# Four shared-expert tasks dealt among the routed ones, and a wait per gather, in an attention and mixture-of-experts layer

## The chip, the cores and the metric

One core of one Trainium2 chip runs the whole layer in one launch. The metric is device microseconds of that core. The kernel before was timed in three runs.

## The reference, cut to what matters

Two batches (B = 2) of 1024 tokens with 256 features pass through causal attention (16 heads of 128) and then through a mixture of experts (32 experts of width 128, 8 chosen per token, and one shared expert of width 256 that every token passes):

```
x = x + attention(layernorm(x))
h = layernorm(x)
scores = sigmoid(h @ router.T)                   # 32 experts in 8 groups of 4
keep the 4 best groups, choose the 8 best experts of them per token (scores + bias)
coeff = 2.5 * scores of the chosen / their sum
out = sum over chosen experts e of coeff[e] * (silu(h @ gate[e].T) * (h @ up[e].T)) @ down[e].T
shared = (silu(h @ shared_gate.T) * (h @ shared_up.T)) @ shared_down.T
x = x + out + shared
```

## The kernel before, in words

**Attention** runs first, in pairs of heads; the two batches follow each other. Every fp32 operand is split into a high and a low part, and a product is three matmuls (`three`, lines 773 to 775). The routing of batch 0 is woven into the attention of batch 1, and its token rows are scattered into a table in DRAM (`xs[0]`), sorted by expert, before attention ends. The routing of batch 1 is not done by then: its steps (`after_attention`, line 130) are inserted between the first 36 steps of the expert stage.

**The expert stage** is a list of 112 tasks (`TASKS`, line 100): 8 shared tasks of batch 0 (one for each 128 tokens), 48 routed tasks of batch 0, 48 routed tasks of batch 1, 8 shared tasks of batch 1. A routed task is two tiles of 128 sorted rows; a tile belongs to one expert, and an expert has at least one tile (the first threshold in `thr`, line 641, is -1), so the first eight experts of a batch may pass in four tasks. What a task does has four parts, each named by a letter in an order that all engines walk: A is gate and up (`gate_up`, line 922, 24 matmuls), then silu on ScalarE (L1158) and the product on VectorE (L1516); B transposes the result (L979); C is down (`down`, line 982, L998) and what takes its output: ScalarE copies a routed one into a buffer to be stored (L1176), VectorE adds a shared one to `acc` (L1525). E exists for routed tasks alone and prepares rows: four transposes on TensorE (L967), a copy on ScalarE (L1183), a subtraction on VectorE (L1528). Step n of the order (`step_items`, line 123) is A of task n + 2, E of task n + 4, B of task n + 1, C of task n.

**Weights** lie split in DRAM (`ws`). SP loads them into a ring of eight slots, 512 KB and 128 KB for an expert (L518, L519). The load of expert e waits until the last tile of expert e - 8 is done (`until_done`, line 521); `relay` (line 504) waits until expert e - 1 has landed, raises `s_w`, on which TensorE waits ahead of A, and only then goes on to the next load, so that two loads are under way at most. The two halves of the shared expert are loaded into ring slots 6 and 7 ahead of everything else; so experts 6 and 7 wait until all shared tasks of batch 0 are done. Batch 1 takes the experts in reverse order, so that eight of them are in the ring already: its ninth expert is the first to be loaded, and waits for the tiles of its first. At the end the shared halves are loaded once more (`again`, line 509).

**Rows** come and go by ScalarE's queue: one 512 KB load for two tasks (L1135), one 512 KB store for two tasks (L1150). **POOL** issues indirect DMAs of 128 rows: 64 scatters of batch 1 (L670), two behind each of the tasks 15 to 46, and then 128 gathers (L741) of the results, two behind each of the tasks 47 to 110 (`behind_task`, line 733). Ahead of the eight gathers of one choice k, POOL reads one number (`need`, L753) and turns it into the waits for the stored results (L756): the largest slot that any token of the batch has as choice k. The gathers land in 64 buffers; those from number 24 on lie where the tokens of batch 0 (`xT_hi`, `xT_lo`) lay, which the shared tasks of batch 0 read. The gathered rows are added to `acc` by VectorE (L1538), and in the last eight steps by TensorE as well (L1069). The tail (from task 104) is the eight shared tasks of batch 1 with these sums between them.

Of the kernel before, what the change touches and what calls it, by code (L numbers as in the profile page):

```python
# [12 lines left out]
P = 128  # L13
# [86 lines left out]
TASKS = [("s", 0, NT), ("m", 0, PT), ("m", 1, PT), ("s", 1, NT)]  # L100
# [6 lines left out]
YQ, XQ, GATHERS = 4, 4, 64  # L107
# [3 lines left out]
def task(g):  # L111

    for what, b, n in TASKS:
        if g < n:
            return what, b, g
        g -= n


def is_rows(g):
    return NT <= g < NT + B * PT  # L120
# [155 lines left out]
def build(nc, ctx, x, w_a, w_b, w_o, router, bias, experts, out):  # L276
# [42 lines left out]
    number_int = sb("number_int", [1, TILES], mybir.dt.int32)[:, :]  # L319
    number, owner = sb("number", [1, TILES]), sb("owner", [1, TILES])  # L320
    need = [sb(f"need{b}", [1, TOPK], mybir.dt.int32) for b in range(B)]
# [40 lines left out]
    later = sb("later", [P, 6 * D])  # L362
# [5 lines left out]
    yg += [t[:, n * D:(n + 1) * D] for t, count in ((later, 6), (below_ring, 12), (raw_a, 4)) for n in range(count)]  # L368
# [16 lines left out]
    worst_of = [w[0:1, P + 80:P + 80 + TOPK] for w in sheet]  # L385
# [36 lines left out]
    s_y, s_y_out, s_y_add = sem("y"), sem("y_out"), sem("y_add")  # L422
    s_ys = [sem(f"ys{n}") for n in range(YQ)]
# [19 lines left out]

    def y_done(b, t):

        return 2 * NT + b * TILES + t
# [4 lines left out]
    def _(sp):  # L451
# [52 lines left out]
        def relay(idx):  # L504

            sp.wait_ge(s_ring[(idx - 2) % RING], 32 * (idx // RING) + 32)
            sp.sem_inc(s_w, 1)

        def again(place):

            slot = (-1 - place) % RING
            loads = sum((idx - 2) % RING == slot for idx in range(2 + E))
            sp.wait_ge(s_ring[slot], 32 * (loads + place // RING))
            sp.sem_inc(s_w, 1)
# [11 lines left out]
        for idx in range(2 + E):  # L526
            if idx == 0:
                sp.wait_ge(s_tables, 1)
            elif idx == 2:
                relay(1)  # L530
                sp.wait_ge(s_pv, PV0 + NP * TRS)
            elif RING <= idx < RING + 2:
                sp.wait_ge(s_y, y_done(0, 0))
            elif idx >= RING + 2:
                until_done(0, idx - 2 - RING)
            load((idx - 2) % RING, E + idx if idx < 2 else idx - 2)
            if idx not in (0, 2):
                relay(idx - 1)
        relay(2 + E - 1)

        for place in range(RING, E):
            if place == RING:
                sp.wait_ge(s_tables, 2)
            until_done(1, E - 1 - (place - RING))
            load((-1 - place) % RING, E - 1 - place)
            if place > RING:
                again(place - 1)
# [18 lines left out]
    def _(pool):  # L566
# [166 lines left out]
        def behind_task(g):  # L733

            pool.wait_ge(s_y, 2 * g + 2)
# [31 lines left out]
    def _(pe):  # L767
# [154 lines left out]
        def gate_up(g):  # L922


            what, b, i = task(g)
# [3 lines left out]
            if what == "s":  # L929
                if i == 0:  # L930
# [726 lines left out]
```

## Time and profile before

| what | us |
|---|---|
| three runs | 1412.75, 1414.63, 1419.43; median 1414.63 |
| the profiled execution: its own time | 1411.63 |
| span of its trace, first to last instruction | 1409.8 |
| mean granted TensorE clock | 0.988 |

All times of the trace count from the start of the span. The profiled execution's own time holds 1.8 us that lie outside the span. The expert stage begins at about 1011 and lasts to the end. In the rows, a line such as L998 is a line of the kernel; an engine with q behind it (POOLq, SPq) is its queue; what stands in brackets is how long the engine was idle before the instruction and what ended that.

### The profile page before, as it was taken

What the parts mean: (1) busy time and instruction counts of PE and PEld (TensorE: products, weight loads), DVE (VectorE), ACT (ScalarE), POOL (GpSimd) and SP (SyncE); (2) the same over time, 40 slices, a digit from 0 to 9 for tenths busy, and PEclk for the clock granted to TensorE, in tenths of its full rate; (3) what the DMA queues carried; (4) which work ended last, traced back from release to release, by engine and by line L of the source; (5) the groups of instructions that cost most, each with busy time, mean ns of one, the idle gap of its engine ahead of it and who ended that gap; (6) DMA issues with size and microseconds to landing.
All of it is one profiled execution on the core that took longest, in us unless ns stands there. A gap on an engine that the chain in (4) does not pass through costs nothing.

```text
span 1409.8 us, 28575 instructions
## 1 busy us (share of the span) xinstructions
PE 1331.8 (94%) x8578; PEld 1173.0 (83%) x8578; DVE 906.3 (64%) x1875; ACT 722.7 (51%) x1688; POOL 572.3 (41%) x587
## 2 busy tenths in 40 slices
PE   5999999999999899999899999999889997899887
PEld 4888888888888788887788888888778897788886
DVE  5667666666667868687876666666676632255535
ACT  2655555555555555554455555555345554455443
POOL 5545535355132223213053645531003664465464
PEclk9999999999999999999999999999999999999999
DMA  3253553535533000000011211020538998999953
GB/s 117 83 172 112 184 168 123 171 105 187 164 120 108 12 20 16 19 12 20 12 45 47 67 37 65 24 86 0 172 111 291 394 354 287 300 391 386 329 172 110
DMA packets 128822, 197.29 MB, mean 140 GB/s; under 512 B 10464, under 2 KB 100064, under 8 KB 128736
## 3 DMA queue, kind: packets, MB, share of 16 engines
q1 hardware_dynamic: 65328, 111.35, 23.6%
q10 hardware_dynamic: 51120, 51.26, 10.8%
q0 software_dynamic: 12288, 33.57, 7.0%
q8 instruction: 50, 0.82, 0.2%
q14 instruction: 36, 0.29, 0.1%
HBM read 109.10 MB, written 87.03 MB: 139 GB/s over the span
## 4 chain that ended last, share of the span: by engine, by line
PE 84%; DVE 6%; issue 3%; ACT 3%; DMA 1%; another core or an unknown queue 1%; ACTq 0%; SPq 0%; POOL 0%; POOLq 0%; DVEq 0%
PE ps_s L773 9%; PE ps_t L832 8%; PE ps_s L775 8%; PE ps_s L774 8%; PE ps_x L773 6%; PE ps_x L774 6%; PE ps_x L775 6%; PE ps_z L773 5%; PE ps_z L775 5%; PE ps_z L774 5%; PE ps_t L998 3%; PE ps_z L998 3%; PE ps_s L967 2%; PE ps_t L773 2%; PE ps_t L774 2%
## 5 line engine op out<-in xcount | busy, mean ns | idle before, releaser
L1108 ACT ACTIVATE prob<-ps_s,neg_max 128x128 f32<-128x128 f32 (+7 forms) x256 | 189.6, 742 | 256.1 <-DVE neg_max L1304 250.0
L1319 DVE TENSOR_TENSOR pT_lo<-ps_t,pT_hi 128x512 fp32r<-128x512 f32 (+2 forms) x320 | 189.6, 604 | 104.8 <-ACT pT_hi L1124 98.6
L1124 ACT ACTIVATE pT_hi<-ps_t 128x512 fp32r<-128x512 f32 (+2 forms) x320 | 161.5, 533 | 94.6 <-PE ps_t L832 92.0
L1304 DVE TENSOR_REDUCE neg_max<-ps_s 128x1 f32<-128x128 f32 (+7 forms) x256 | 187.1, 749 | 13.6 <-PE ps_s L775 8.5
L670 POOL DMA_INDIRECT xs<-xn,slots x128 | 127.5, 996 | 132.9 <-PE ps_z L998 57.5
L832 PE MATMUL ps_t<-ident,prob 128*128 128x128 f32 x1152 | 170.7, 274 | 9.1 <-ACT prob L1108 3.9
L832 PEld LDWEIGHTS ps_t<-ident,prob 128*128 128x128 f32 x1152 | 136.8, 140 | 32.6 <-DVE pT_lo L1319 5.7
L773 PE MATMUL ps_s<-k_hi,q_hi 128*128 128x512 f32 (+2 forms) x384 | 154.7, 403 | 0.0
L1516 DVE TENSOR_TENSOR h<-sg,ps_s 128x256 f32<-128x256 f32 x112 | 47.0, 419 | 162.9 <-ACT sg L1158 133.2
L773 PE MATMUL ps_s<-ring,a_hi 128*128 x384 | 126.0, 328 | 15.1 <-issue 7.3
L775 PE MATMUL ps_s<-k_hi,q_lo 128*128 128x512 f32 (+2 forms) x384 | 133.7, 348 | 0.0
L774 PE MATMUL ps_s<-k_lo,q_hi 128*128 128x512 f32 (+2 forms) x384 | 132.7, 346 | 0.0
L585 POOL TENSOR_TENSOR a_hi<-raw_a,zero 128x512 fp32r<-128x512 f32 x32 | 33.4, 1042 | 243.3 <-PE ps_x L775 158.3
L773 PE MATMUL ps_z<-pT_hi,v_hi 128*128 128x512 f32 (+2 forms) x320 | 121.8, 381 | 0.5 <-DVE pT_lo L1319 0.5
L1158 ACT ACTIVATE sg<-ps_s 128x256 f32<-128x256 f32 x112 | 43.7, 390 | 146.1 <-PE ps_s L775 83.3
L775 PE MATMUL ps_z<-pT_hi,v_lo 128*128 128x512 f32 (+2 forms) x320 | 115.4, 361 | 0.0
L774 PE MATMUL ps_z<-pT_lo,v_hi 128*128 128x512 f32 (+2 forms) x320 | 115.3, 360 | 0.0
L774 PE MATMUL ps_s<-ring,a_hi 128*128 x384 | 109.8, 286 | 1.0 <-issue 0.9
L775 PE MATMUL ps_s<-ring,a_lo 128*128 x384 | 109.1, 284 | 1.0 <-issue 1.0
L1334 DVE SCALAR_TENSOR_TENSOR acc<-ps_t,inv_sum,acc 128x256 f32<-128x256 f32 x256 | 108.3, 475 | 0.3 <-PE ps_t L775 0.3
L773 PEld LDWEIGHTS ps_s<-ring,a_hi 128*128 128x128 f32 x384 | 74.3, 193 | 26.3 <-issue 24.0
L585 POOL TENSOR_TENSOR o_hi<-raw_o,zero 128x256 fp32r<-128x256 f32 x32 | 20.7, 648 | 167.5 <-PE ps_z L775 166.9
(302 smaller groups left out, 3688.6 us busy)
## 6 DMA issues: line engine op xcount, KB each, us to landing
ring<-ws SPq DMA_DIRECT2D x60, 512.0 KB
xs<-taken SPq DMA_DIRECT2D x16, 1536.0 KB, 9.7
xq<-xs ACTq DMA_DIRECT2D x48, 512.0 KB
xs<-yq ACTq DMA_DIRECT2D x48, 512.0 KB
ws<-split_to SPq DMA_DIRECT2D x34, 512.0 KB, 3.1
raw<-experts_dram SPq DMA_DIRECT2D x34, 256.0 KB, 3.4
raw_a<-w_a_dram SPq DMA_DIRECT2D x15, 512.0 KB, 4.5
ring_down<-experts_dram SPq DMA_DIRECT2D x60, 128.0 KB
```

Of the source, the lines that this page charges most:

```text
L585: pool.tensor_tensor(hi, src, zero[:, 0:1].to_broadcast([P, src.shape[-1]]), ALU.add).then_inc(s_pool, 1)
L670: pool.indirect_dma_start(xs[b], bass.IndirectOffsetOnAxis(ap=slots[b][:, t, k:k + 1], axis=0), xn[:, t, :], None).then_inc(s_xs[b], 16)
L773: pe.matmul(to, w_hi, m_hi, start=start, stop=False, skip_group_check=joins)
L774: pe.matmul(to, w_hi, m_lo, start=False, stop=False, skip_group_check=joins)
L775: return pe.matmul(to, w_lo, m_hi, start=False, stop=stop, skip_group_check=joins)
L832: last = pe.transpose(bank[:, j * P:(j + 1) * P], prob[c][:, j, n * P:(n + 1) * P], ident[:, :])
L998: last = pe.matmul(to, hT[g % 2][:, at], downs[g][j], start=what == "m" or j == 0, stop=what == "m" or j == 1)
L1108: act.activation(prob[c][:, j, 0:width(r)], ps_s[r % 2][:, 0:width(r)], ACT.Exp, bias=neg_max[:, r:r + 1], accum_out=row_sum[:, c, j:j + 1 ...
L1124: act.activation(to, ps_t[m % 2][:, j * P:], ACT.Copy).then_inc(s_hi, 1)
L1304: dve.tensor_reduce(neg_max[:, r:r + 1], ps_s[r % 2][:, 0:width(r)], AX.X, ALU.max, negate=True).then_inc(s_max, 1)
L1319: dve.tensor_tensor(lo, ps_t[m % 2][:, j * P:], hi.bitcast(F32), ALU.subtract).then_inc(s_bank_free, 1)
L1334: last = dve.scalar_tensor_tensor(to, ps_t[m % 2][:, j * D:(j + 1) * D], inv_sum[:, c, q:q + 1], to, ALU.mult, ALU.add)
```

## The change

The task list becomes: 4 shared tasks of batch 0, then the routed tasks with one shared task of batch 0 behind each of the routed tasks 26, 34, 42 and 50 (counted over both batches), then the 8 shared tasks of batch 1. The number of tasks stays 112; the last routed task stays at place 103. The pacing of scatters and gathers still counts places in the list. A semaphore of its own counts shared tasks, and the shared expert gets a place of its own in SBUF (made from the padding below the ring), so that its two halves are loaded once, experts 6 and 7 wait for nothing at the start, and the reload at the end is gone. The gather buffers become 60. `need` becomes 64 numbers a batch: each gather reads the largest slot of its own choice and its own 128 tokens and turns it into four waits, where this was done for each eighth gather.

```diff
-TASKS = [("s", 0, NT), ("m", 0, PT), ("m", 1, PT), ("s", 1, NT)]
+LEAD, DEALT_BEHIND = 4, (26, 34, 42, 50)
+NSH = SI // I
...
-YQ, XQ, GATHERS = 4, 4, 64
+YQ, XQ, GATHERS = 4, 4, 60
...
+def dealt():
+    shared = [("s", 0, i) for i in range(NT)]
+    result = shared[:LEAD]
+    del shared[:LEAD]
+    for u in range(B * PT):
+        result.append(("m", *divmod(u, PT)))
+        if u in DEALT_BEHIND:
+            result.append(shared.pop(0))
+    return result + shared + [("s", 1, i) for i in range(NT)]
+TASKS = dealt()
...
-    need = [sb(f"need{b}", [1, TOPK], mybir.dt.int32) for b in range(B)]
+    need = [sb(f"need{b}", [1, NT * TOPK], mybir.dt.int32) for b in range(B)]
...
-    below_ring = sb("below_ring", [P, 12 * D])
     ring_cols = sb("ring", [P, RING * WC], F32R)
+    above_ring = sb("above_ring", [P, 4 * D])
+    shared_gu = [sb(f"shared_gu{n}", [P, 2 * GU], F32R)[:, :] for n in range(NSH)]
+    shared_down = [sb(f"shared_down{n}", [P, D])[:, :] for n in range(NSH)]
...
-        for idx in range(2 + E):
-            if idx == 0:
-                sp.wait_ge(s_tables, 1)
-            elif idx == 2:
-                relay(1)
-                sp.wait_ge(s_pv, PV0 + NP * TRS)
-            elif RING <= idx < RING + 2:
-                sp.wait_ge(s_y, y_done(0, 0))
-            elif idx >= RING + 2:
-                until_done(0, idx - 2 - RING)
-            load((idx - 2) % RING, E + idx if idx < 2 else idx - 2)
-            if idx not in (0, 2):
-                relay(idx - 1)
+        sp.wait_ge(s_tables, 1)
+        for n in range(NSH):
+            sp.dma_start(shared_gu[n].bitcast(F32), ws[E + n]).then_inc(s_shared, 16)
+            sp.dma_start(shared_down[n], experts[E + n][:, GU:]).then_inc(s_shared, 16)
+        sp.wait_ge(s_pv, PV0 + NP * TRS)
+        for e in range(E):
+            if e >= RING:
+                until_done(0, e - RING)
+            load(e % RING, e)
+            if e > 0:
+                relay(0, e - 1)
...
-        for n in range(2):
-            until_done(1, E - 1 - (E + n - RING))
-            load((-1 - E - n) % RING, E + n)
-            again(E + n - 1)
-        again(E + 1)
...
             for k in range(TOPK):
-                quad = pool.value_load(need[b][0:1, k:k + 1], min_val=0, max_val=TILES * P - 1) >> 9
-                for n in range(YQ):
-                    stored = ((quad + (YQ - n)) >> 2) + b * PT // 2 // YQ
-                    pool.wait_ge(s_ys[n], stored * 16 + YS0)
-                pool.sem_inc(s_need, 1)
                 for t in range(NT):
+                    at = t * TOPK + k
+                    quad = pool.value_load(need[b][0:1, at:at + 1], min_val=0, max_val=TILES * P - 1) >> 9
+                    for n in range(YQ):
+                        stored = ((quad + (YQ - n)) >> 2) + b * PT // 2 // YQ
+                        pool.wait_ge(s_ys[n], stored * 16 + YS0)
+                    pool.sem_inc(s_need, 1)
                     i = b * NT * TOPK + k * NT + t
...
-                act.wait_ge(s_gu, g - 1)
-                act.activation(xs_hi[g % 2], ps_xT[u % 2], ACT.Copy).then_inc(s_xs_hi, 1)
+                act.wait_ge(s_gu, 1 if u < 2 else routed_at(u - 2) + 1)
+                act.activation(xs_hi[u % 2], ps_xT[u % 2], ACT.Copy).then_inc(s_xs_hi, 1)
...
-                    step(dve.tensor_reduce(worst_of[k], worst_row[k].rearrange("p (t k) -> p k t", k=TOPK),
-                                           AX.X, ALU.min))
-                    ready()
-                    dve.tensor_scalar(need[k][:, :], worst_of[k], -1.0, BIG,
+                    dve.tensor_scalar(need[k][:, :], worst_row[k], -1.0, BIG,
                                       ALU.mult, ALU.add).then_inc(s_x_free, 1)
```

## Rows read from the trace of the kernel before

**Rows 1.** The page: DMA, mean busy share of 16 DMA engines, 40 slices.
```profile
DMA  3253553535533000000011211020538998999953
```

**Rows 2.** Windows: busy us (instructions) of each engine, granted clock, DMA share, GB/s.
```profile
core 0: us, PE busy (x) PEld busy (x) DVE busy (x) ACT busy (x) POOL busy (x), PEclk, DMA share, GB/s
1005.00:1060.00 55.00, 47.44 (x315) 41.98 (x314) 38.30 (x123) 22.98 (x48) 1.02 (x1) 0.94 0.47 148
1060.00:1340.00 280.00, 257.11 (x1816) 236.52 (x1815) 133.06 (x265) 142.28 (x331) 152.34 (x154) 0.98 0.98 344
...
1166.00:1178.00 12.00, 6.19 (x36) 5.75 (x37) 1.60 (x3) 2.39 (x6) 3.87 (x5) 0.86 0.98 343
1212.00:1222.00 10.00, 5.15 (x24) 4.64 (x23) 1.18 (x4) 2.14 (x6) 2.47 (x3) 0.73 0.96 314
```

**Rows 3.** Timeline of PE, four waits: start us, us, line, form [idle <-releaser].
```profile
1054.35 0.27 PE L898 MATMUL ps_x<-seen,ones 128*128 128x256 bf16 x1 [2.69 <-DVE seen L1435]
...
1169.41 0.58 PE L773 MATMUL ps_s<-ring,a_hi 128*128 x1 [3.54 <-issue]
...
1176.28 0.39 PE L773 MATMUL ps_s<-ring,a_hi 128*128 x1 [2.40 <-SPq L507]
...
1217.50 0.58 PE L773 MATMUL ps_s<-ring,a_hi 128*128 x1 [4.85 <-SPq L514]
```

**Rows 4.** Timeline of PE: C of tasks 45, 46; 56, 57, 58; 101, 102.
```profile
1164.84 1.03 PE L998 MATMUL ps_z<-ring_down,hT 128*128 x4
...
1172.85 1.03 PE L998 MATMUL ps_t<-ring_down,hT 128*128 x4
...
1208.70 1.03 PE L998 MATMUL ps_t<-ring_down,hT 128*128 x4
...
1211.62 1.03 PE L998 MATMUL ps_z<-ring_down,hT 128*128 x4
...
1221.50 1.91 PE L998 MATMUL ps_t<-ring_down,hT 128*128 x4
...
1366.48 1.03 PE L998 MATMUL ps_z<-ring_down,hT 128*128 x4
...
1368.99 1.03 PE L998 MATMUL ps_t<-ring_down,hT 128*128 x4
```

**Rows 5.** Timeline of PE: one same matmul of A behind each wait at 1169 and 1176.
```profile
1171.07 0.41 PE L774 MATMUL ps_s<-ring,a_hi 128*128 x1
...
1176.87 0.28 PE L774 MATMUL ps_s<-ring,a_hi 128*128 x1
```

**Rows 6.** Timeline of SP: the load of batch 1's ninth expert.
```profile
1210.09 0.33 SPq L518 DMA_DIRECT2D ring<-ws  x1
```

**Rows 7.** Source views of L1528 and L1525, VectorE: ns min/median/max, first and last start.
```profile
L1528 DVE TENSOR_TENSOR a_lo<-ps_s,a_hi x96: 627/692/703, 1035.6 to 1363.3; 128x512 fp32r<-128x512 f32 x96
...
L1525 DVE TENSOR_TENSOR acc<-ps_t,acc x8: 414/418/425, 1018.3 to 1402.1; 128x256 f32<-128x256 f32 x8
```

**Rows 8.** Source views of L753 and L757, POOL's queue: all, two checks by themselves.
```profile
L753 POOLq TENSOR_LOAD <-need x16: 286/296/882, 1180.0 to 1384.7; - x16
...
L753 POOLq TENSOR_LOAD <-need x1: 290/290/290, 1191.0 to 1191.0; - x1
...
L757 POOLq EVENT_SEMAPHORE  x1: 17/17/17, 1192.1 to 1192.1; - x1
...
L753 POOLq TENSOR_LOAD <-need x1: 287/287/287, 1328.0 to 1328.0; - x1
...
L757 POOLq EVENT_SEMAPHORE  x1: 17/17/17, 1336.7 to 1336.7; - x1
```

**Rows 9.** POOL's gathers: source view of L741, one buffer; timeline, two gathers.
```profile
L741 POOL DMA_INDIRECT yg<-xs,slots x48: 943/948/1025, 1182.2 to 1330.3; - x48
...
1193.75 0.94 POOL L741 DMA_INDIRECT yg<-xs,slots  x1 [0.30 <-issue]
...
1402.20 0.95 POOL L741 DMA_INDIRECT xn<-xs,slots  x1 [0.30 <-issue]
```

More of the change, by code:

```diff
@@ L106, with routed_at @@
 ADDS = NT * TOPK + BY_DVE * TOPK
-YQ, XQ, GATHERS = 4, 4, 64
+YQ, XQ, GATHERS = 4, 4, 60
 SCATTER_FROM, GATHER_FROM = 15, 15 + NT * TOPK // 2
[L111 to L116, printed above, removed]
+def dealt():
[8 more added lines that the diff above has]
+TASKS = dealt()
 def is_rows(g):
-    return NT <= g < NT + B * PT
+    return g < NTASK and TASKS[g][0] == "m"
+def routed_at(u):
+    return TASKS.index(("m", *divmod(u, PT)))
 def step_items(n):
@@ L367, in build @@
     yg += [t[:, d, n * D:(n + 1) * D].bitcast(F32) for t in (xT_hi, xT_lo) for d in range(ND) for n in range(S // D)]
-    yg += [t[:, n * D:(n + 1) * D] for t, count in ((later, 6), (below_ring, 12), (raw_a, 4)) for n in range(count)]
+    yg += [t[:, n * D:(n + 1) * D] for t, count in ((later, 4), (above_ring, 4), (raw_a, 4)) for n in range(count)]
     yg += [xn[:, t, :] for t in range(NT)]
@@ L442, in build, with done @@
     X_TOKENS = X0 + X_LAST + count_of(LAST, ("Y", 2 * NC - 1, ND - 1)) + 1
+    def done(g):
+        what, b, i = TASKS[g]
+        return (s_y, 2 * (b * PT + i) + 2) if what == "m" else (s_y_shared, b * NT + i + 1)
     def y_done(b, t):
-        return 2 * NT + b * TILES + t
+        return b * TILES + t
     block = ctx.enter_context(nc.Block())
@@ L502, in _, with relay @@
         pair(NP - 1, PAIRS - 1, None, 0, False)
[L504 to L513, printed above, removed]
+        def relay(b, place):
+            sp.wait_ge(s_ring[place % RING if b == 0 else (-1 - place) % RING],
+                       32 * (place // RING + (1 if b == 0 else E // RING)))
             sp.sem_inc(s_w, 1)
@@ L546, in _ @@
             if place > RING:
-                again(place - 1)
-        for n in range(2):
-            until_done(1, E - 1 - (E + n - RING))
-            load((-1 - E - n) % RING, E + n)
-            again(E + n - 1)
-        again(E + 1)
+                relay(1, place - 1)
+        relay(1, E - 1)
         for n in range(B * NT // 2):
@@ L922, in gate_up @@
         def gate_up(g):
-            what, b, i = task(g)
+            what, b, i = TASKS[g]
             if g < 2:
@@ L929, in gate_up @@
             if what == "s":
-                if i == 0:
-                    pe.wait_ge(s_w, 2 if b == 0 else 2 + E + E - RING + 2)
+                if i == 0 and b == 0:
+                    pe.wait_ge(s_shared, 32 * NSH)
                 if i == 0 and b == 1:
                     pe.wait_ge(s_x_free, X_TOKENS)
-                weights[g] = ring[RING - 2:] if b == 0 else [ring[RING - 1], ring[RING - 2]]
-                downs[g] = ring_down[RING - 2:] if b == 0 else [ring_down[RING - 1], ring_down[RING - 2]]
+                weights[g], downs[g] = shared_gu, shared_down
                 at = slice(b * S + i * P, b * S + (i + 1) * P)
@@ L944, in gate_up @@
                 downs[g] = [down_cols[:, bass.ds(a * D, D)] for a in at]
[L945 to L946 removed]
+                pe.wait_ge(s_w, second + (1 if b == 0 else 1 + E - RING))
+                pe.wait_ge(s_xs_lo, b * PT + i + 1)
                 cuts = [[slice((j * ND + d) * P, (j * ND + d + 1) * P) for d in range(ND)] for j in range(2)]
[L948 removed]
+                rows = [[(xs_hi[i % 2][:, c], xs_lo[i % 2][:, c]) for c in cut] for cut in cuts]
             for j in range(2):
@@ L982, in down @@
         def down(g):
-            what, _, _ = task(g)
+            what, _, _ = TASKS[g]
             if g == NTASK - 1:
@@ L991, in down @@
             else:
-                before, b2, i2 = task(g - 2)
+                before, b2, i2 = TASKS[g - 2]
                 if before == "s":
@@ L1153, in moe @@
         def moe(kind, g):
-            what, b, i = task(g)
-            u = g - NT
+            what, b, i = TASKS[g]
+            u = b * PT + i
             if kind == "A":
@@ L1508, in moe @@
         def moe(kind, g):
-            what, b, i = task(g)
-            u = g - NT
+            what, b, i = TASKS[g]
+            u = b * PT + i
             if kind == "A":
```

31 lines of the change are left out of this document (14 added, 17 removed).

## Prediction

> **What bounds the kernel now.** I read the page's slices first: the DMA engines are a third to a half busy up to slice 13, nearly idle to slice 28, and from slice 31 (1057 us) they stand at 8 to 9 tenths for eight slices [rows 1]. That is the expert stage, so I cut it by windows: from 1060 to 1340 the DMA share is 0.98 at 344 GB/s, while TensorE is busy 257.11 of 280 us [rows 2]. Both are near their end; TensorE sets the pace where data are there, DMA where they are not. Ahead of it, from 1005 to 1060, DMA stands at 0.47 and TensorE is busy 47.44 of 55 us [rows 2]: here the routing of batch 1, a chain through VectorE, holds TensorE up, the longest wait being 2.69 us for `seen` [rows 3].
>
> Next I listed C of all 112 tasks from TensorE's timeline. A step with E takes 2.92 us (C of task 56 to 57), a step without takes 2.51 (101 to 102) [rows 4]; so an E costs 0.41. Two places stand out. **Stall A**, the end of batch 0: C of 45 to 46 takes 8.01 us, 5.09 over a step [rows 4], of it 3.54 in one wait, and the next A waits 2.40 more for SP [rows 3]: 7.49 in all. SP's relay is the releaser: many one-tile experts follow each other there, and their loads come late. **Stall B**, the start of batch 1: C of 57 to 58 takes 9.88, 6.96 over a step [rows 4], of it 4.85 a wait for SP's `again` [rows 3], the load of the ninth expert, issued at 1210.09 [rows 6], when task 56 had its first tile done, and wanted by A of task 60. The rest of A's and B's excess is the clock: behind the wait of 3.54 a matmul of gate and up takes 0.41 us, behind that of 2.40 it takes 0.28 [rows 5], and the granted clock is 0.86 and 0.73 in the two stretches [rows 2]; both are means over time at TensorE's two levels, 1.2 and 2.4 GHz.
>
> **The change part by part.** The number of steps stays 112 and each keeps its 24 + 2 + 4 matmuls, and there are still 96 E; so the change is worth what it changes in stalls, and I sum by place.
>
> *Start.* Tasks 4 to 7 become routed. Four E move into steps 0 to 3, where TensorE has most of the 7.6 us idle [rows 2]; their 4 x 0.41 = 1.6 us come off later steps. Against it, two of their subtractions, 2 x 0.69 on VectorE [rows 7], stand ahead of the normalisation that the routing waits for: +1.4. For it, four shared additions, 4 x 0.42 [rows 7], leave VectorE ahead of the 2.69 us wait: -1.7. ScalarE gets four copies more for them, beside TensorE. Sum -1.9; bounds +1.4 (no E hidden, the additions were no part of the chain, and only the subtractions count) and -3.3 (subtractions fall into VectorE's idle time). Rows are there early enough: E needs the first 512 KB load, which ScalarE issues behind A of task 0, within attention; the first expert's load starts with the end of attention, three steps ahead of A of task 4, as the load of an expert ahead of its task does now. If that cover fails, the bound is one wait like stall B's, 4.85 [rows 3], which I leave to the slower side.
>
> *Shared tasks behind 26, 34, 42, 50.* A dealt task needs no row, no store and no expert, so its step is time in which the loads go on. The ring frees expert 15's slot with the last of its tiles, in routed task 29 by the routing of the reference's inputs; from there to task 41, which ends stall A, one dealt task lies in between (behind 34). It takes the place of idle time: -2.9. POOL still issues two scatters a task by place in the list, so one step more in that span means two more, 2 x 131 KB, at 344 GB/s [rows 2] 0.8 us of DMA ahead of the loads: +0.8. Sum -2.1, bounds 0 (the loads slip by the whole step) and -7.5 (stall A goes). The task behind 26 comes before that span and covers nothing: 0. Stall B: with a shared task behind routed task 50, one step more lies between the ninth expert's load and its A: 4.85 - 2.9 leaves a wait of 1.9 us. That is shorter than the 2.40 behind which matmuls kept 0.28 [rows 5], so the clock's part, 6.96 - 4.85 = 2.1, goes too. Sum -5.0, bounds 0 and -7.0. The task behind 42 meets no long wait: 0. It brings the loads of batch 1's rows one step nearer to the last scatters, which are paced by place; POOL, which waits for the same scatters, gets to its first check at 1180.0 [rows 8], and 0 to 2 us of ScalarE's time hang on this, hidden while TensorE has two steps in hand.
>
> *The reload.* Two loads of 655 KB go from the saturated stretch: 1.31 MB at 344 GB/s [rows 2] is 3.8 us of all DMA engines. They come late, when stalls are small, so I take half: -1.9; bounds 0 and -3.8. SP's stores of batch 0 come free sooner and hold nobody up. Experts 6 and 7 load sooner, into a stretch with DMA at 0.47 [rows 2]: 0.
>
> *One check per gather.* 56 more a batch, each a load of 0.296 us and register work; from load to the last instruction of a check 1.1 us (1191.0 to 1192.1) [rows 8]. In that case the gathers stayed 1.25 us apart, the one behind the check starting 0.30 us after its predecessor [rows 9]: the queue runs ahead of its engine. Two gathers a step, 2.5 us, fit into 2.92; behind POOL wait only sums of 13 tasks later in batch 0. At the end the last four gathers come back to back, and the last starts 7.6 us before the span ends [rows 9], so their spacing is on the path: three checks, each 1.1 plus some issue against 1.25: +0.4; bounds 0 and 3 x 1.1 = +3.3. The Trainium skill puts the floor of a register load from memory (`tensor_load`) at about 600 ns ("DMA: Bandwidth & Descriptors", Latency and other measured facts), which speaks against a check per gather: as an estimate from that page the term would be about +1.3 instead. The trace has 0.296 for that load, so I stay with +0.4.
>
> *The finer wait itself.* Before choice 3 of batch 1, POOL stood from 1328.0 to 1336.7 for rows that were not stored [rows 8]. With a number per token tile some of these gathers go sooner, but by the inputs' slots the tiles' maxima differ by one or two stores, and in the tail the gathers wait for tasks, not stores: 0 at the end. Sixty buffers instead of 64: sums run 13 tasks ahead of the reuse: 0. One small reduction less on VectorE: 0.
>
> Sum: -1.9 - 2.1 - 5.0 - 1.9 + 0.4 = -10.5 us. The profiled execution took 1411.63 and would take 1401.1; it stands 3.0 below the median of the runs, 1414.63, from which the forecast is **1404**. About 0.5%, 7.1 us, is what a measurement of this kernel can tell from no change.
>
> **The rivals.** *Given back at full DMA.* From 1060 to 1340 the DMA engines are full [rows 2]; a step more gives ScalarE's and POOL's queues time for their transfers too, and the loads could slip by as much as the step adds. Then A, B and the reload give 0, and the start -1.9 and the end +0.4 leave -1.5: 1413. For it: share 0.98 and 0.96 in the stalls. Against it: rows and stores are counted by tasks, of which a dealt one brings none. The Trainium skill has that rule ("Trainium Kernel Development and Optimization", Key Constraints): queues of all issuing engines run on the same 16 DMA engines and interleave; the trace agrees, with all three queues in the share of 0.98.
>
> *Both stalls go.* DMA gets its work four tasks, 4 x 2.92 = 11.7 us, earlier, into a stretch that stood at 0.47 [rows 2]; if that head start is kept, A and B vanish (-7.5 - 7.0), with the start -1.9, the reload -3.8 and +0.4: -19.8, 1395. Against it: the ring has eight slots, so a head start cannot be stored in weights.
>
> *POOL becomes the bound* (slower). If a check can't run ahead of the gather before it when each gather has one, a gather takes 0.95 + 0.30 + 1.1 = 2.35 us. The 128 gathers have from 1182.2 to 1402.2 [rows 9], 1.72 us each: from there on it decides, and at 2.35 the end comes 128 x 0.63 = 81 us later: 1495. Against it: the check at 1191.0, which was hidden [rows 8, 9]; for it: that was one check among eight gathers.
>
> **How the numbers follow.** The forecast, -7 to -16, gets 0.53; both stalls gone 0.13; given back 0.24; POOL 0.10. That no store wait is freed is in the forecast already. So faster 0.66, same 0.24, slower 0.10. The range leaves out POOL and the ends of the two others: 1393 (the bounds of A, B and the reload nearly all gained) to 1414 (the start's bound or the last gathers' against nothing but half of B). It is as wide as these bounds; the forecast's own is 1399 to 1408.
>
> **What would show it.** Right: the wait ahead of batch 1's ninth expert near 1.9 us with matmuls at 0.28 behind it, stall A shorter by two to three microseconds, tasks 4 to 7 at 2.9 us a step, gathers at 1.25 to 1.4 us back to back, 56 ring loads for 60. Wrong: waits for SP as long as now, gathers evenly over 1.7 us apart, a new wait in steps 0 to 10 on `s_w` or on VectorE, or ScalarE standing ahead of the first rows of batch 1.

## The result, and the profile after

The change made the kernel slower: 1427.73 us (median of 10 runs, 1422.60 to 1431.09) against 1415.03 (10 runs, 1412.65 to 1419.43), a ratio of 1.0081 [1.0062, 1.0099]. The forecast was 1404 and the range ended at 1414. The profiled execution spans 1427.3 us, 17.5 more than that of before.

First the windows of the changed kernel, which answer to [rows 2]: busy us and instructions of each engine, granted clock, DMA share, GB/s.

```profile
core 0: us, PE busy (x) PEld busy (x) DVE busy (x) ACT busy (x) POOL busy (x), PEclk, DMA share, GB/s
1005.00:1060.00 55.00, 47.01 (x321) 41.17 (x320) 39.89 (x131) 26.59 (x55) 2.06 (x2) 0.97 0.59 196
1060.00:1340.00 280.00, 264.97 (x1911) 250.65 (x1911) 139.69 (x273) 153.12 (x343) 145.75 (x147) 0.98 0.94 331
1340.00:1427.00 87.00, 50.60 (x267) 41.35 (x265) 28.09 (x65) 19.91 (x57) 43.15 (x45) 0.80 0.36 106
```

Up to 1340 TensorE does more than before: 264.97 us of work where it did 257.11, with the DMA engines at 0.94 instead of 0.98. The time is lost behind that, where TensorE works 50.60 of 87 us. C of tasks 66, 96, 103 (the last routed one) and 111 cuts the stage; first TensorE's timeline of the kernel before, then that of the changed one (start us, us, line, operation).

```profile
1246.01 1.03 PE L998 MATMUL ps_t<-ring_down,hT 128*128 x4
...
1350.76 1.06 PE L998 MATMUL ps_t<-ring_down,hT 128*128 x2
...
1371.50 0.81 PE L998 MATMUL ps_z<-ring_down,hT 128*128 x3
...
1401.57 0.59 PE L998 MATMUL ps_z<-ring_down,hT 128*128 128x256 f32 x2
```

```profile
1245.06 1.03 PE L1006 MATMUL ps_t<-ring_down,hT 128*128 x4
...
1334.21 0.60 PE L1006 MATMUL ps_t<-ring_down,hT 128*128 x2
...
1353.12 0.60 PE L1006 MATMUL ps_z<-ring_down,hT 128*128 x2
...
1409.21 0.59 PE L1006 MATMUL ps_z<-shared_down,hT 128*128 128x256 f32 x2
```

The 17.5 us come out of three pieces. Up to task 66 the kernels are within 1 us. From 66 to 103 the changed one takes 108.1 where the old one took 125.5: 17.4 **less**; between 66 and 96 that is 2.97 us a task against 3.49. From 103 to 111 it takes 56.1 against 30.1, and behind 111 another 18.1 against 8.2: 35.9 **more**.

What is late there is the gathers. Source views of the changed kernel, which answer to [rows 8] and [rows 9]: L763 and L767 are the first and the last instruction of a check on POOL's queue, L749 is the gather (ns min/median/max, first and last start).

```profile
L763 POOLq TENSOR_LOAD <-need x128: 283/289/1160, 1183.4 to 1418.1; - x128
...
L767 POOLq EVENT_SEMAPHORE  x128: 17/17/17, 1184.8 to 1419.2; - x128
...
L749 POOL DMA_INDIRECT yg<-xs,slots x56: 947/947/1191, 1185.6 to 1420.0; - x56
```

There are 128 checks now, and the last takes 1.1 us from load to last instruction, as in [rows 8]. In the whole trace no two gathers start less than 1.67 us apart; the usual distance is 1.72 and the mean (1420.02 - 1185.62) / 127 = 1.85. POOL's timeline shows the space between two, 0.80 to 0.83 where [rows 9] had 0.30:

```profile
1340.53 0.95 POOL L749 DMA_INDIRECT yg<-xs,slots  x1 [0.80 <-issue]
1342.31 0.95 POOL L749 DMA_INDIRECT xT_hi<-xs,slots  x1 [0.83 <-issue]
```

And what hangs on them, in the timeline of all engines (in brackets the idle time ahead, and what ended it):

```profile
1402.39 0.95 POOL L749 DMA_INDIRECT xn<-xs,slots  x1 [0.76 <-issue]
1403.45 0.48 DVE L1546 SCALAR_TENSOR_TENSOR acc<-xn,ck,acc 128x256 f32<-128x256 f32 x1 [1.26 <-DMA xn<-xs,slots]
1403.85 0.41 DVE L1524 TENSOR_TENSOR h<-sg,ps_s 128x256 f32<-128x256 f32 x1
...
1404.41 0.66 PE L987 MATMUL ps_t<-ident,h 128*128 128x128 f32 x2 [10.13 <-DVE h L1524]
...
1420.02 0.95 POOL L749 DMA_INDIRECT yg<-xs,slots  x1 [0.77 <-issue]
```

VectorE's sums wait for gathers one by one; the next task's `h` stands behind them in VectorE's order, and TensorE waits 10.13 us for that `h`. The last gather starts at 1420.02, 17.8 us later than in [rows 9], and the end comes 17.5 us later.

TensorE's waits in the changed kernel, which answer to [rows 3]:

```profile
1056.00 0.27 PE L907 MATMUL ps_x<-seen,ones 128*128 128x256 bf16 x1 [2.30 <-DVE seen L1443]
...
1163.30 0.38 PE L782 MATMUL ps_s<-ring,a_hi 128*128 x1 [1.65 <-SPq L529]
...
1171.16 0.58 PE L782 MATMUL ps_s<-ring,a_hi 128*128 x1 [4.65 <-SPq L529]
...
1212.84 0.38 PE L782 MATMUL ps_s<-ring,a_hi 128*128 x1 [1.49 <-SPq L529]
...
1241.33 0.53 PE L782 MATMUL ps_s<-ring,a_hi 128*128 x1 [4.54 <-SPq L529]
```

Stall A is as long as it was (1.65 + 4.65 against 3.54 + 2.40). The wait of stall B fell from 4.85 to 1.49, but a new one of 4.54 stands ten tasks later, again for a load of weights.

### The profile page after: what moved, and what is told of

Same layout as the page of the kernel before. It is cut to its first block, busy times and chain, and to the rows that moved or that the text cites. A ratio compares the mean times of both kernels' runs of the same rounds, so it can differ in the third digit from the quotient of the medians.

```text
span 1427.3 us, 29429 instructions
## 1 busy us (share of the span) xinstructions
PE 1331.0 (93%) x8578; PEld 1175.2 (82%) x8578; DVE 911.2 (64%) x1873; ACT 729.5 (51%) x1688; POOL 571.1 (40%) x587
## 4 chain that ended last, share of the span: by engine, by line
PE 78%; DVE 7%; issue 5%; DMA 3%; ACT 2%; POOLq 2%; another core or an unknown queue 1%; POOL 1%; SPq 1%; ACTq 0%; DVEq 0%
PE ps_s L782 8%; PE ps_t L841 8%; PE ps_s L784 8%; PE ps_s L783 7%; PE ps_x L782 6%; PE ps_x L784 6%; PE ps_x L783 6%; PE ps_z L782 5%; PE ps_z L783 4%; PE ps_z L784 4%; DMA ring_down<-experts_dram 3%; PE ps_z L1006 2%; PE ps_t L1006 2%; PE ps_s L975 2%; PE ps_t L782 2%
```

## The experiments

Two questions: which part loses the time behind task 103, and which part gains it ahead of it. The table holds all runs; the gathers' usual distance is the median of their starts, the fourth column is C of task 66 to 96 divided by 30, and the ratio is to the kernel before on the same chip.

| run | gathers us apart (least, usual) | last gather | us a task, 66 to 96 | C 103 to 111 | ratio |
|---|---|---|---|---|---|
| before | 1.25, 1.25 | 1402.2 | 3.49 | 30.1 | |
| changed | 1.67, 1.72 | 1420.0 | 2.97 | 56.1 | 1.0081 [1.0062, 1.0099] |
| e1 | 1.24, 1.25 | 1402.4 | 3.36 | 30.1 | 0.9965 [0.9943, 0.9988] |
| e2 | 1.67, 1.72 | 1420.6 | 2.99 | 54.2 | 1.0119 [1.0082, 1.0155] |
| e3 | 1.24, 1.30 | 1405.3 | 3.39 | 31.7 | one run |
| e4 | 1.24, 1.25 | 1401.7 | 3.36 | 33.9 | one run |
| e5 | 1.24, 1.25 | 1401.4 | 3.41 | 29.9 | 0.9976 [0.9955, 0.9997] |
| e6 | 1.24, 1.25 | 1414.8 | 3.09 | 55.0 | 1.0085 [1.0055, 1.0115] |
| e7 | 1.25, 1.67 | 1403.4 | 3.55 | 29.5 | 0.9988 [0.9972, 1.0004] |
| e8 | 1.24, 1.25 | 1410.2 | 3.03 | 53.0 | 1.0043 [1.0025, 1.0061] |
| e9 | 1.25, 1.72 | 1404.4 | 3.04 | 40.6 | 1.0022 [1.0003, 1.0041] |
| e10 | 1.25, 1.29 | 1395.1 | 3.26 | 30.3 | 0.9969 [0.9948, 0.9990] |
| e11 | 1.24, 1.25 | 1396.0 | 3.14 | 51.0 | 1.0039 [1.0019, 1.0058] |
| e12 | 1.25, 1.26 | 1393.3 | 3.41 | 43.5 | 1.0046 [1.0021, 1.0071] |
| e13 | 1.24, 1.27 | 1394.2 | 3.34 | 34.2 | 1.0013 [0.9987, 1.0039] |
| e14 | 1.25, 1.34 | 1407.9 | 3.48 | 31.4 | 0.9960 [0.9942, 0.9979] |
| e15 | 1.25, 1.34 | 1416.0 | 3.65 | 34.6 | 1.0038 [1.0018, 1.0057] |
| e16 | 1.24, 1.28 | 1411.0 | 3.40 | 34.8 | 0.9970 [0.9947, 0.9994] |
| e17 | 1.25, 1.47 | 1401.2 | 3.37 | 29.9 | 0.9942 [0.9916, 0.9968] |
| e18 | 1.67, 1.72 | 1424.2 | 3.06 | 48.9 | 1.0081 [1.0055, 1.0107] |

### The two halves of the change

**e1**: the changed kernel with one check per choice, as before the change (diff against the changed kernel).

```diff
-                for t in range(NT):
-                    at = t * TOPK + k
-                    quad = pool.value_load(need[b][0:1, at:at + 1], ...) >> 9
...
+                quad = pool.value_load(need[b][0:1, k:k + 1], ...) >> 9
...
+                for t in range(NT):
```

> The changed kernel with one part undone: one check per choice (8 numbers a batch), as before; the dealt tasks, the shared expert's own place and the 60 buffers stay. Theory 1 (POOL's queue: a check ahead of every gather keeps gathers 1.67 us or more apart, and the last of 128 then comes late): gathers back to back 1.25 us apart, C of task 103 near 1353 as in the changed kernel, the tail from there 38 us as before instead of 74, so about 1391 of span and 1395 of time, 20 below the kernel before. Theory 2 (the dealt order itself makes the tail late): slower than before, the tail still above 60 us. Theory 3 (the waits for stored rows, not the checks, hold the gathers): coarser waits hold them at least as long, 1425 or more.

**e2**: the kernel before with the check per gather and nothing else (`number_int` shares `owner`'s place, for room).

```diff
+                    at = t * TOPK + k
+                    quad = pool.value_load(need[b][0:1, at:at + 1], ...) >> 9
```

> The other part alone: the kernel before, its task list, ring and reload, with a check per gather (64 numbers a batch). Theory 1: gathers 1.67 us or more apart and 1.85 in the mean, as in the changed kernel, so the last starts at about 1182 + 127 x 1.85 = 1417 instead of 1402 and the time is 1425 to 1432, 10 to 17 above the kernel before. Theory 2: as the kernel before, 1415. Theory 3: as before or somewhat faster, since each wait is shorter.

e1 is faster than the kernel before, e2 slower by at least as much as the changed one: the check alone makes the loss. But e1 missed what was expected of it. Its middle stayed at 3.36 us a task, and e2, which deals nothing, has the quick middle (2.99). So the quick middle comes with the check too, not from dealing.

**e3, e4**: e1 with half of a check ahead of each gather: only its register load (e3), or only what follows it, sums, waits and increment, written for a value loaded once per choice (e4).

```diff
+                    pool.value_load(need[b][0:1, k:k + 1], ...)         # e3
+                    for n in range(YQ):                                 # e4
+                        stored = ((quad + (YQ - n)) >> 2) + b * PT // 2 // YQ
+                        pool.wait_ge(s_ys[n], stored * 16 + YS0)
+                    pool.sem_inc(s_need, 1)
```

> As the dealt kernel with one check per choice, and ahead of each further gather the load of the number alone, without the four waits (the loaded value is not used). Theory 1 with the load as the cost: 0.29 + 0.16 us of queue time a gather, gathers about 1.4 us apart, time below 1400. If the whole check had to be there for a cost, 1.25. Theories 2 and 3 as for the dealt kernel with one check.

> As the dealt kernel with one check per choice, and ahead of each further gather the four register sums, the four waits and the increment again, with the value loaded once per choice, so that these waits are passed already. Theory 1 with the register work as the cost: gathers about 1.3 to 1.5 us apart; if the load is what costs, 1.25. Theory 3 (waits that are not passed yet cost): 1.25 and the time of the dealt kernel with one check.

Either fits beside a gather (usual distance 1.30 and 1.25). But e4 ran less than its source says: ahead of these gathers its trace has two semaphore instructions each and no register instruction, so the sums were not repeated, and what they cost by themselves was not tried. In the changed kernel the whole chain, in which the sums need the loaded value, takes 1.16 us in the median, and the queue needs another 0.56 us, in which it issues the gather, before the next load: 1.72, the usual distance, where a gather without a check takes 1.25. In e3 the same two parts are 0.52 and 0.51, which 1.25 hides.

**e5**: all eight shared tasks in front again, coarse check; the shared weights keep their own place and nothing is reloaded.

```diff
-LEAD, DEALT_BEHIND = 4, (26, 34, 42, 50)
+LEAD, DEALT_BEHIND = 8, ()
```

> The changed kernel with all eight shared tasks of batch 0 in front again and one check per choice: what is left of the change is the shared weights' own place and the missing reload. Theory 1 (the dealing itself is worth next to nothing, since its stalls only move; the own place and the missing reload carry the 5 us that the dealt order with the coarse check gained): ratio to before 0.995 to 0.998, and both stalls at their old places (some 3.5 and 2.4 us behind task 45, 5 us at task 58). Rival (the dealing carries it): ratio 1.000 within 0.002. Second rival (the dealing costs something and the rest is worth more than 5 us): ratio under 0.994.

The first theory held: 0.9976 against e1's 0.9965, with intervals that overlap nearly whole, so what dealing adds to the own place and the missing reload can't be told from nothing. The profiled executions of before and e1 span 1409.8 and 1409.7 us, so where e1's 5 us of the medians lie isn't shown.

### Why the middle gets quicker

**e6, e8**: no check is added; the gathers are held back by waits for a constant number of tasks, growing to eight, in the order of before (e6) and in the dealt one (e8).

```diff
-                        behind_task(GATHER_FROM + i // 2)
+                        on_time = GATHER_FROM + i // 2
+                        behind_task(max(on_time, min(on_time + min(i // 10, 8), NS // 2 + B * PT - 1)))
```

> The kernel before with its coarse check and old order; the gathers alone are held back by constant waits, growing from none at gather 0 to eight tasks from gather 80 on, and none is held beyond the last routed task. Nothing is added to the queue's work. Theory (the quicker middle of the changed kernel comes from gathers that are spread thinner over the DMA engines while these are full, whatever spreads them): task 103 ends at 1353 to 1360 in place of 1371, the last gather starts at 1390 to 1400, and the time falls to 1400 to 1408. Rival (the quicker middle comes from the check's finer look or from something else that the check changes): task 103 stays at 1368 to 1373 and the time is the same or up to 10 us longer.

> The changed order and places with one check per choice, and the gathers held back as in the paced kernel before. Theory (spread gathers quicken the middle, and the own place of the shared weights is worth 5 us beside it): 5 us under the paced kernel before, so 1395 to 1403, with task 103 at 1350 to 1357. Rival (both draw on the same spare time of the DMA engines): the same time as the paced kernel before within 2 us.

Half right: the middle goes to 3.09 and 3.03 us a task without any check, and e8 is 4 to 6 us under e6 (by medians and by ratios). But the time rose in both: behind task 103 the rest of the gathers ran back to back, and there TensorE stood 17.3 us in one wait (e6). What stopped there is told at e12.

**e7, e9**: the changed kernel with the check per gather in batch 0 alone (e7) or in batch 1 alone (e9), one check per choice in the other.

```diff
-                    at = t * TOPK + k
+                    if b == 0 or t == 0:                                # e9: b == 1
+                        at = t * TOPK + k if b == 0 else k
```

> The changed kernel, with its check per gather for batch 0's 64 gathers alone; batch 1 has one check per choice again. Theory 1 (the check's 1.7 us per gather costs time only where the gathers are the last work, behind task 103, and helps while the DMA engines are full): the first 64 gathers 1.7 us apart, the others 1.25 where nothing else holds them, task 103 at 1355 to 1362, the last gather by 1400, time 1398 to 1407, which is under both kernels. Rival (the loss comes from the check wherever it stands): half of the step between the dealt order with the coarse check (1409.6) and the changed kernel (1427.7), so about 1418.

> The changed kernel with its check per gather for batch 1's 64 gathers alone; batch 0 has one check per choice. Theory (what counts is how far the gathers run behind the tasks: ahead of task 103 that relieves the DMA engines, behind it every gather that is left costs its 1.25 to 1.7 us): the first 64 gathers 1.25 us apart until some 1295, the middle slow until there and 2.95 us per task from there on, task 103 at 1360 to 1366, the last gather at 1400 to 1408, time 1405 to 1414. Rival (any check per gather in batch 1 costs the whole loss, since the tail has the gathers of batch 1 alone): 1424 to 1430.

Both missed their middle and their time (medians 1412.7 and 1417.5, where at most 1407 and 1414 were expected), the middle in a way that names the place: e7's task 103 came at 1373.2, later than the 1355 to 1362 expected, e9's at 1353.3, sooner than 1360 to 1366. ScalarE's waits (releaser, us in total, times, longest; "remote" is a releaser that the view can't name). In the kernel before, 1246 to 1351, with gathers at 1.25 us:

```profile
ACT sg L1158 <- remote: 23.9, 7, 3.7
...
ACT yq L1176 <- remote: 2.6, 2, 1.5
```

In the changed kernel, 1245 to 1334, that releaser does not occur:

```profile
ACT sg L1166 <- PE ps_s L784: 15.9, 19, 0.8
ACT sg L1166 <- issue: 9.6, 11, 1.2
ACT yq L1184 <- issue: 2.5, 12, 0.2
```

In e7, whose checks end with gather 63 (gather 64 starts at 1302.4), none from 1170 to 1306, and from 1306 to 1350:

```profile
ACT sg L1168 <- remote: 10.8, 2, 6.6
ACT yq L1186 <- remote: 5.2, 1, 5.2
ACT a_hi L1193 <- remote: 4.6, 1, 4.6
...
ACT hT L1178 <- remote: 2.2, 1, 2.2
```

In e9, whose checks begin with gather 64 (1286.8), from 1200 to 1286.5 this, and none from there to 1334:

```profile
ACT sg L1168 <- remote: 18.4, 6, 3.4
```

So ScalarE is stopped for some 3 us at a time (up to 6.6 in e7) while gathers have no check between them, and is not while they have one. It switches within a few microseconds of the place where the checks begin or end. In the kernel before, the stop ahead of `sg` is followed 0.1 us later by ScalarE's own load of rows, and the stops come about once per such load. The first line here is the last of the matmuls that `sg` waits for:

```profile
1293.15 0.28 PE L775 MATMUL ps_s<-ring,a_lo 128*128 x1
...
1295.97 0.38 ACT L1158 ACTIVATE sg<-ps_s 128x256 f32<-128x256 f32 x1 [3.31 <-remote]
1296.06 0.40 ACTq L1135 DMA_DIRECT2D xq<-xs  x1
...
1302.58 0.38 ACT L1158 ACTIVATE sg<-ps_s 128x256 f32<-128x256 f32 x1 [3.44 <-remote]
1302.66 0.40 ACTq L1135 DMA_DIRECT2D xq<-xs  x1
```

What `sg` waits for is the semaphore increment that this matmul carries. The matmul ends at 1293.43 (ends of matmuls are modelled), but the trace records its increment at 1295.94, and `sg` starts 0.03 us later; no instruction ends at that time, hence "remote". From 1185 to 1400, 116 of 249 recorded increments of TensorE in the kernel before lie over 0.5 us behind the end of their matmul, up to 6.0 us; those of the other engines are 0.01 us late at most. In the changed kernel, e2 and e18 none is over 0.05 us late from 1185 to 1420. In e7 it is none of 117 up to 1302 and 40 of 97 from 1306 to 1400, in e9 51 of 102 up to 1286.5 and none of 109 behind 1288. So ScalarE is held by TensorE's late increments. Whether the matmuls themselves end late or only their increments, modelled ends can't tell.

**e10**: one check for two gathers, 32 numbers a batch.

```diff
+                    if t % 2 == 0:
+                        at = t // 2 * TOPK + k
```

> The changed kernel with one check for two gathers (32 numbers a batch): the queue then needs about (1.25 + 1.7) / 2 = 1.48 us per gather, which is half of a task of 2.95 us. Theory (the queue's time per gather against half a task decides): gathers keep up with the tasks, none is left behind task 103 that was not left in the kernel before, last gather at 1390 to 1402, task 103 at 1358 to 1370, time 1400 to 1411, under the kernel before. Rival (a check costs something beside the queue, whatever its number): between the dealt order with one check per choice and the changed kernel, 1416 to 1420.

As expected behind task 103 (30.3 us, last gather at 1395.1) and in its ratio, 0.9969; the middle, 3.26, is only a little quicker, and ScalarE's stops are there.

**e11, e12**: the dealt order with one check per choice; the last gathers do not wait for shared tasks any more (e12), and all are held back by up to four tasks besides (e11).

```diff
-                        behind_task(GATHER_FROM + i // 2)
+                        behind_task(min(GATHER_FROM + i // 2, NS // 2 + B * PT - 1))                     # e12
+                        behind_task(min(GATHER_FROM + i // 2 + min(i // 16, 4), NS // 2 + B * PT - 1))   # e11
```

> The changed order and places with one check per choice; gathers held back by up to four tasks in place of eight, and none waits for a task behind the last routed one. Theory (half of the hold-back gives most of the quick middle and leaves 24 gathers of 1.25 us behind task 103): task 103 at 1355 to 1362, last gather at 1388 to 1396, time 1395 to 1405. Rival (the middle's gain and the tail's price are equal per gather): the same as the kernel that only frees the tail.

> The changed order and places with one check per choice, as in the first experiment; the last 15 gathers do not wait for the shared tasks behind task 103 any more. Theory (with the coarse check the end hangs on tasks and gathers alike behind task 103, where the tasks alone take 30 us): last gather at 1388 to 1393 in place of 1402, and the time at most 4 us lower than the first experiment's 1409.6. Rival (the last gather's date sets the end): 8 to 12 us lower, 1398 to 1402.

Both theories of e12 fell: the last gather starts 9 us sooner, and the time is longer than e1's by some 11 us (1.0046 against 0.9965). e11 comes out like e12, as its rival had it. From e12's timeline, then its windows:

```profile
1393.24 0.38 ACT L1166 ACTIVATE sg<-ps_s 128x256 f32<-128x256 f32 x1 [12.70 <-issue]
1393.29 0.94 POOL L750 DMA_INDIRECT yg<-xs,slots  x1 [0.30 <-issue]
...
1396.79 2.08 PE L1077 MATMUL ps_s<-xT_hi,xq 128*128 128x256 f32 x4 [12.70 <-ACT xq L1238]
```

```profile
core 0: us, PE busy (x) PEld busy (x) DVE busy (x) ACT busy (x) POOL busy (x), PEclk, DMA share, GB/s
1384.00:1394.00 10.00, 0.09 (x1) 0.00 (x0) 1.32 (x4) 0.38 (x1) 7.56 (x9) 0.73 0.35 100
```

ScalarE does nothing from 1380.54 to 1393.24, though TensorE had finished its input at about 1383 by the modelled ends, and goes on as the last gather starts. TensorE and VectorE wait for it in turn. Here too increments of TensorE are late: two whose matmuls end at 1383.2 and 1384.1 are recorded at 1396.0 and 1396.8 (the one that `sg` waits for is not among the records). The DMA engines are a third busy. So it is not full DMA engines that stop ScalarE here.

**e13**: e12 with a memset of 128 columns on POOL behind each of the last 16 gathers, into a tile that nobody reads any more.

```diff
+                    if 112 <= i < 128:
+                        pool.wait_ge(s_fill, i - 112 + 1)
+                        pool.memset(raw_b[:, 0:128], 0.0).then_inc(s_fill, 1)
```

> The kernel of the freed tail (dealt order, one check per choice, the last gathers not waiting for the shared tasks), with a memset of 128 columns behind each of its last 16 gathers on GpSimd; the memset goes into a tile that nobody reads any more. It stood 12.7 us with ScalarE stopped while the last gathers ran back to back and the DMA engines were a third busy. Theory (a back-to-back row of gathers stops ScalarE, whatever the DMA engines' load): spacing 1.55 to 1.75 us in the tail, no wait of ScalarE over 4 us with no releaser, time 1406 to 1413. Rival (the stop comes from elsewhere, such as the freed order of gathers and adds): the stop of 10 to 13 us stays, time 1417 to 1422.

The last gathers came to some 1.4 us (1384.5 to 1394.2 for seven), not 1.55 to 1.75. The long stop is gone (longest wait of TensorE there 2.2 us), and task 103 to 111 takes 34.2 us where e12 took 43.5. The ratio, 1.0013, does not exclude either kernel.

**e14, e15, e16**: a memset behind each of the first 96 gathers in place of checks: 128 columns in the dealt order (e14) and in that of before (e15), 64 columns (e16).

```diff
+                    if 0 <= i < 96:
+                        pool.wait_ge(s_fill, i + 1)
+                        pool.memset(raw_b[:, 0:128], 0.0).then_inc(s_fill, 1)     # e16: 0:64
```

> The changed order and places with one check per choice, and a memset of 128 columns behind each of the first 96 gathers on GpSimd in place of the check: the gathers can't follow each other at 1.25 us. Theory (spacing by itself quickens the middle): spacing 1.55 to 1.75, the middle at 2.95 to 3.05 us per task, task 103 at 1352 to 1360, and since the last 32 gathers need 1.25 us each, the last gather at 1390 to 1402; time 1396 to 1407, under both kernels. Rival (only fewer gathers ahead of task 103 relieve it, and those then follow behind it): 1408 to 1416.

> The kernel before, its order and places untouched, with the same memset behind each of the first 96 gathers. Theory (spacing by itself): task 103 at 1352 to 1362 in place of 1371, time 1399 to 1410, so under the kernel before without any part of the change. Rival: the same as before or slower.

> As the spaced kernel of the dealt order with a memset of 64 columns, so some 1.45 to 1.55 us per gather, which is half of a task of 2.95 us. Theory (any opening between two gathers is enough): the same quick middle, the gathers keep up with the tasks, last gather 1385 to 1395, time 1393 to 1404. Rival (the middle needs the 1.7 us): task 103 at 1362 to 1370 as with one check for two gathers, time 1405 to 1411.

All three missed: a memset took 0.22 us and opened the gathers to 1.28 to 1.34 only; the middle stayed at 3.40 to 3.65, ScalarE's stops too.

**e17**: 288 columns. **e18**: the changed kernel with 147 KB more per later load of batch 1, on SP's queue.

```diff
+                        pool.memset(raw_b[:, 0:288], 0.0).then_inc(s_fill, 1)     # e17
...
             load((-1 - place) % RING, E - 1 - place)
+            sp.wait_ge(s_fill, 16 * (place - RING) + 1)                           # e18
+            sp.dma_start(raw_b[:, 0:288], ws[E - 1 - place][:, 0:288]).then_inc(s_fill, 16)
```

> The changed order and places with one check per choice, and a memset of 288 columns behind each of the first 96 gathers: with 128 columns a gather took 1.34 us, of which the memset was 0.22, so 1.5 to 1.6 here. Theory A (an opening of this size between gathers is what quickens the middle): 2.95 to 3.05 us per task between tasks 66 and 96, no stop of ScalarE without a releaser over 1 us there, task 103 within 117 us of task 66, time 0.985 to 0.994 of before. Theory B (the DMA engines' load counts, and at 1.55 us nearly as many gathers pass ahead of task 103 as at 1.25): 3.2 to 3.5 us per task, ratio 0.995 to 1.000.

> The changed kernel as it is, with its check per gather; behind each later load of weights of batch 1 SyncE loads 147 KB more of the same weights into a tile that nobody reads, some 14 times (2.1 MB) between tasks 66 and 103, which is about what the slower gathers had spared the DMA engines there. Theory A (spacing counts): the stage between tasks 66 and 96 stays at 2.95 to 3.05 us per task but for waits on weights that show SyncE's queue as their releaser. Theory B (load counts): it goes back to 3.3 to 3.5 us per task, with stops of ScalarE that show no releaser, as in the kernel before; the gathers stay 1.7 us apart under either.

e18 clears the DMA engines' load: windows of the changed kernel's middle, then of e18's:

```profile
1245.00:1334.00 89.00, 88.91 (x662) 85.47 (x660) 55.19 (x116) 55.62 (x120) 45.78 (x47) 1.00 1.01 356
```

```profile
1253.60:1345.50 91.90, 90.31 (x663) 86.32 (x662) 55.23 (x116) 55.52 (x121) 44.25 (x47) 0.99 1.03 365
```

Share 1.03 where the kernel before has 0.98, and still 3.06 us a task and no stop with a hidden releaser. e17 does not clear the spacing: at a usual distance of 1.47 its middle is 3.37 and ScalarE's stops ahead of `sg` there are 12.1 us. 88 of 241 increments of TensorE are over 0.5 us late (1185 to 1400). So an opening of that size is not enough, or it isn't the opening but the check's own work; which of the two stays open.

Over all 20 kernels the middle goes with how late TensorE's increments are between tasks 66 and 96. With a mean of 0.01 us it takes 2.97 to 3.06 us a task (changed, e2, e18), with 0.41 to 0.47 it takes 3.03 to 3.09 (e6, e8, e9), with 0.71 it takes 3.14 (e11), and with 0.90 to 1.21 it takes 3.26 to 3.65 (the others).

## Why the prediction was wrong

**One check per gather** is the step that failed: +0.4 with bounds up to +3.3, put on the last four gathers alone. The reason given was that a check of 1.1 us is hidden since "the queue runs ahead of its engine". That was true of one check among eight gathers; with one at each the queue has no lead left. A check and a gather take 1.67 us and more of it, and half a task in the quick middle is 2.97 / 2 = 1.49, so the gathers fall behind the tasks all along and come due behind task 103. e1 and e2 show that the check makes the loss, and "gathers evenly over 1.7 us apart", one of the prediction's own signs of being wrong, is what the trace after has. The sum "two gathers a step, 2.5 us, fit" counted the gathers alone.

The rival **POOL becomes the bound** had the mechanism and the point from which it decides, 1.72 us a gather, and a chance of 0.10. Its price was too high: 2.35 us put the check behind the gather, but the queue works while the gather runs, and the mean was 1.85. From first to last the gathers took 220.0 us before and take 234.4 now, 14.4 more, and the first starts 3.4 later: that makes the 17.8 at the last gather. The argument against it was a single check from [rows 8, 9].

The Trainium skill's floor of about 600 ns for a `tensor_load` ("DMA: Bandwidth & Descriptors", Latency and other measured facts) spoke against this step too, and the prediction set it aside for the trace. The trace after has a median of 0.289 us, so the number was rightly taken from the trace; the load's price was not the error, as e3 shows, but the chain behind it.

**The start**, -1.9: not there. From C of task 0 to C of task 10 before took 39.8 us, the changed kernel 40.3, though the wait for `seen` fell from 2.69 to 2.30. The DMA share from 1005 to 1060 did rise, from 0.47 to 0.59.

**Stall A**, -2.1: nothing (6.30 us of waits against 5.94). **Stall B**, -5.0: the wait at the ninth expert fell even below the 1.9 forecast, to 1.49, but 4.54 came ten tasks later. From C of task 10 to C of task 66 all of it is worth 190.7 - 188.1 = 2.6 us where 7.1 were summed. Even that is not shown to be a gain: in the other dealt kernels, one profiled execution each, this stretch lies anywhere from 186.5 (e7) to 193.8 (e18), in e1 at 192.1. This fits the rival **given back at full DMA** for the dealt tasks: the loads that follow are late in the place of the ninth one.

**The reload**, -1.9, was not tried by itself; with the shared weights' own place it is in e5's 0.9976, about 3 us. **The finer wait**, 0: not tried without its checks.

Not foreseen at all: that gathers with a check at each quicken the middle by 17.4 us. It hid half of the loss of 35.9 us behind task 103. The prediction took the middle's pace for that of TensorE and the DMA engines; the runs tie part of it to TensorE's late increments, which come and go with the slow middle.

One count is wrong without any effect on the sum: gate and up are 12 matmuls a task in the trace, not 24.

The best version found is the dealt order without the check per gather: 0.9965 (e1), and 0.9942 with e17's memsets, with intervals that overlap.

## What to carry to other kernels

A check in a queue that once hid among many transfers does not hide when each transfer has one: compare check plus issue with the time that each transfer has, here half a task. Price a row that hid once by asking what lead it used up. And when a change slows one engine, look for what that engine's pace was holding up, in both directions.

## What the runs showed of the hardware that was not expected

A row of indirect DMAs 1.25 us apart goes together with stops of ScalarE of about 3 us, and of 12.7 us in e12 and 22.7 in e6. With a check at each, 1.67 us apart or more, there is no such stop between 1185 and the end, in the changed kernel, e2 and e18 (ScalarE's longest wait there, 14.3 us behind task 103, stands behind TensorE's own wait for `h`), with the DMA engines at a share of up to 1.03; in e12 they stop ScalarE at a share of 0.35.

What ScalarE waits for is TensorE's semaphore increments, recorded up to 6.0 us behind the modelled ends of their matmuls in the kernel before, 12.8 in e12 and 17.7 in e6. Up to 1400 us, increments over 0.5 us late occur in all traces only where POOL's indirect DMAs run: during the scatters of batch 0 (726 to 945 in the kernel before), and from 1076 on, behind the start of those of batch 1, to the gathers' end. Why they come late was not found.

POOL's queue takes a register load, or four waits on values that it has already, beside a gather at little visible price (1.30 and 1.25 us), and load, dependent sums and waits together at 0.42 us more than the gather alone (1.67).
